# The combinations of the new state made on GpSimd instead of VectorE

**Trace summary.** How to read it: one execution, slowest core, us unless ns; L and a number is a source line. 1 busy time by engine, 2 the same in 40 slices (tenths; PEclk the granted TensorE clock), 3 DMA queues, 4 the chain that set the end, 5 groups by cost and what they waited for, 6 DMA issues and landing times.

```text
span 1028.3 us, 17396 instructions
## 1 busy us (share of the span) xinstructions
PE 991.8 (96%) x7189; PEld 586.3 (57%) x7189; DVE 657.1 (64%) x1116; ACT 577.3 (56%) x812; POOL 30.0 (3%) x52
## 2 busy tenths in 40 slices
PE   3979999999999999999999999999999999999998
PEld 2628999999954754654444444444444444444446
DVE  5797999999979683495347344553367234724456
ACT  5578799999581261282565236632655246523654
POOL 4021110000000000000000000000000000000000
PEclk9999999999999999999999999999999999999999
DMA  8920111230141040033003300240013201232002
GB/s 153 107 91 2 44 43 63 73 115 28 56 99 16 2 79 5 1 68 98 1 11 57 77 1 6 47 83 11 1 36 67 42 1 21 54 70 82 1 0 83
DMA packets 106889, 48.67 MB, mean 47 GB/s; under 512 B 90037, under 2 KB 103738, under 8 KB 105786
## 3 DMA queue, kind: packets, MB, share of 16 engines
q1 hardware_dynamic: 103738, 43.36, 17.0%
q0 software_dynamic: 2304, 4.20, 4.1%
q10 hardware_dynamic: 768, 0.00, 0.0%
HBM read 34.88 MB, written 4.26 MB: 38 GB/s over the span
## 4 chain that ended last, share of the span: by engine, by line
PE 76%; DVE 10%; ACT 2%; issue 1%; DVEq 0%; ACTq 0%
PE ps L830 22%; PE ps L818 15%; PE ps L822 15%; PE ps L572 11%; PE ps L623 4%; PE ps L756 4%; DVE arena L1495 3%; DVE arena L1482 2%; PE ps L713 1%; DVE arena L1427 1%; PE ps L733 1%; PE ps L966 1%; PE ps L627 1%; DVE arena L1433 0%; ACT arena L534 0%
## 5 line engine op out<-in xcount | busy, mean ns | idle before, releaser
L830 PE MATMUL ps<-arena 128*128 128x512 fp8e4 x1120 | 243.7, 379 | 2.0 <-issue 1.8
L1106 ACT ACTIVATE arena<-arena 128x2048 fp8e4<-128x2048 f32 x96 | 184.1, 1988 | 7.7 <-PE ps L756 6.0
L830 PEld LDWEIGHTS ps<-arena 128*128 128x128 f16 x1120 | 109.3, 98 | 134.7 <-issue 1.5
L818 PE MATMUL ps<-arena 128*128 128x512 f16 x720 | 175.0, 379 | 0.0
L822 PE MATMUL ps<-arena 128*128 128x512 f16 x720 | 175.0, 379 | 0.0
L756 PE MATMUL ps<-arena 128*128 128x132 f16 x2048 | 126.1, 222 | 4.2 <-DVE arena L1427 4.1
L756 PEld LDWEIGHTS ps<-arena 128*128 128x128 fp8e4 x2048 | 120.7, 98 | 6.2 <-issue 3.4
L818 PEld LDWEIGHTS ps<-arena 128*128 128x128 f16 x720 | 70.4, 98 | 85.0
L822 PEld LDWEIGHTS ps<-arena 128*128 128x128 f16 x720 | 70.4, 98 | 85.0
L572 PE MATMUL ps<-arena 128*128 128x512 fp8e4 x512 | 110.8, 379 | 0.0
L1229 ACT ACTIVATE arena<-ps,b_col 128x512 f32<-128x512 f32 x80 | 54.7, 684 | 67.1 <-PE ps L822 41.0
(11 more groups left out here) (161 smaller groups left out, 1006.4 us busy)
## 6 DMA issues: line engine op xcount, KB each, us to landing
arena<-source_scores SPq DMA_DIRECT2D x8, 1024.0 KB, 4.7
arena<-in_adj_t POOLq DMA_DIRECT2D x16, 256.0 KB, 20.5
arena<-arena SPq DMA_TRANSPOSE x160, 2.5
arena<-in_x SPq DMA_DIRECT2D x2, 1024.0 KB, 7.6
residual<-arena SPq DMA_DIRECT2D x1, 2048.0 KB, 7.7
arena<-residual SPq DMA_DIRECT2D x1, 2048.0 KB, 8.2
out<-arena SPq DMA_DIRECT2D x8, 256.0 KB, 2.2
arena<-in_l_r_t SPq DMA_DIRECT2D x3, 256.0 KB, 6.4
```

The source lines that it names most:

```text
L818: t_.matmul(PS[:, bank, :], WQG[gate][:, a, k, o], QT[:, b, k, c * CH:(c + 1) * CH], start=(first and k == 0 and a == b == 0), stop=False, ...
L830: mm = t_.matmul(PS[:, bank, :], left(i, s), right(i), start=(first and i == i0 and s == 0), stop=(i == i1 - 1 and s == 1), skip_group_che ...
L1106: a_.activation(MS[:, n % NM, :], SBC[h % 2], ACT.Relu, scale=BIG, bias=BIGS[:, h, t:t + 1], saturate=False).then_inc(y_act, 1)
```

**Old kernel.**

| what | value |
|---|---|
| median of three runs | 1031.33 us |
| the profiled execution's own time | 1030.16 us |
| its span in the trace | 1028.3 us |
| TensorE matmuls busy | 991.8 us (96%) |
| VectorE busy | 657.1 us (64%) |
| ScalarE busy | 577.3 us (56%) |
| GpSimd busy | 30.0 us (3%) |
| VectorE, the 32 low parts in the steps (L1824) | 22.0 us, mean 687 ns |
| VectorE, the 32 combinations in the steps (L1831, L1837, L1843, L1849) | 4 x 5.5 us, mean 684 to 693 ns |

**Task.**

```python
Af = A.astype(prop_state.dtype)
AfT = Af.T
state = prop_state
for _ in range(N_STEPS):                       # 5
    s_in = state @ in_W.T + in_b
    s_out = state @ out_W.T + out_b
    a_in = Af @ s_in
    a_out = AfT @ s_out
    a = jnp.concatenate([a_in, a_out, state], axis=-1)
    r = jax.nn.sigmoid(a @ r_W.T + r_b)
    z = jax.nn.sigmoid(a @ z_W.T + z_b)
    joined = jnp.concatenate([a_in, a_out, r * state], axis=-1)
    h_hat = jnp.tanh(joined @ h_W.T + h_b)
    state = (1.0 - z) * state + z * h_hat
out = jnp.tanh(state @ o1_W.T + o1_b) @ o2_W.T + o2_b
```

**Modification.** The combinations and their low parts in the first four steps move from VectorE's program, where they stood between the instructions of the gates, to a loop of their own at the end of GpSimd's program. Each keeps its waits, and their order among themselves is nearly kept; they now run beside VectorE's work. ScalarE still rounds the high parts, at the same places in its program. GpSimd waits at the start of a step for the six sums that read CF.

```diff
             pool.wait_ge(m_used, H * T)
             g.memset(NROW[:, :], 0.0).then_inc(bn_zero, 1)
+
+            def gates_mixed(step):
+                def state(k2, c):
+                    return SN[:, k2, c * CH:(c + 1) * CH]
+                def slot_free(n, slot):
+                    pool.wait_ge(mix_f, (step + 1) * 8 + n)
+                    before = max([m for m in range(n) if MIX_SLOT[m] == slot] + [-1]) + 1 + (step + 1) * 8
+                    pool.wait_ge(mix_hi, before)
+                    pool.wait_ge(mix_lo, before)
+                def mix_low(n):
+                    pool.wait_ge(mix_hi, (step + 1) * 8 + n + 1)
+                    g.tensor_tensor(CT[n][:, 1, :], CF[:, MIX_SLOT[n], :], CT[n][:, 0, :], ALU.subtract)\
+                        .then_inc(mix_lo, 1)
+                def mix_three(n, c):
+                    pool.wait_ge(new_f, step * (K * NC) + K * (c + 1))
+                    slot_free(n, MIX_SLOT[n])
+                    g.tensor_tensor(CF[:, MIX_SLOT[n], :], state(0, c), state(1, c), ALU.subtract).then_inc(mix_f, 1)
...
+                pool.wait_ge(u_sum, 6 * (step + 1))
+                mix_three(0, 0)
+                mix_low(0)
+                mix_one(1, 1)
+                mix_two(2, 1)
+                mix_low(1)
+                mix_low(2)
+                mix_four(3, 1)
+                mix_three(4, 2)
+                mix_low(3)
+                mix_low(4)
+                mix_one(5, 3)
+                mix_two(6, 3)
+                mix_low(5)
+                mix_four(7, 3)
+                mix_low(6)
+                mix_low(7)
+
+            for step in range(STEPS - 1):
+                gates_mixed(step)
...
                 reset(3)
                 update(2)
-                if step < STEPS - 1:
-                    mix_low(2)
-                    mix_four(3, 1)
                 if step == STEPS - 1:
                     output_low(0)
                 update(3)
-                if step < STEPS - 1:
-                    mix_one(5, 3)
-                    mix_two(6, 3)
-                    mix_low(5)
-                    mix_four(7, 3)
-                    mix_low(6)
-                    mix_low(7)
```

More of the change, by code:

```diff
@@ L482, in _, with mix_one, mix_two, mix_four @@
             g.memset(NROW[:, :], 0.0).then_inc(bn_zero, 1)
+            def gates_mixed(step):
[14 more added lines that the diff above has]
+                    g.tensor_tensor(CF[:, MIX_SLOT[n], :], state(0, c), state(1, c), ALU.subtract).then_inc(mix_f, 1)
+                def mix_one(n, c):
+                    pool.wait_ge(new_f, step * (K * NC) + K * (c + 1))
+                    slot_free(n, 0)
+                    g.tensor_tensor(CF[:, 0, :], state(1, c - 1), state(1, c), ALU.add).then_inc(mix_f, 1)
+                def mix_two(n, c):
+                    pool.wait_ge(mix_f, (step + 1) * 8 + n)
+                    slot_free(n, 1)
+                    g.tensor_tensor(CF[:, 1, :], CF[:, 0, :], state(0, c - 1), ALU.subtract).then_inc(mix_f, 1)
+                def mix_four(n, c):
+                    pool.wait_ge(mix_f, (step + 1) * 8 + n)
+                    slot_free(n, 0)
+                    g.tensor_tensor(CF[:, 0, :], state(0, c), CF[:, 1, :], ALU.subtract).then_inc(mix_f, 1)
+                pool.wait_ge(u_sum, 6 * (step + 1))
[15 more added lines that the diff above has]
+                mix_low(7)
@@ L1748, in state @@
                     return SN[:, k2, c * CH:(c + 1) * CH]
[L1750 to L1761, removed]
                 def bias(gate, c):
@@ L1771, in bias @@
                                 .then_inc(rz_deg, 1)
-                        if k2 == 0 and step < STEPS - 1:
-                            between(gate, c)
                 def reset(c):
@@ L1783, in reset @@
                     bias(1, c)
-                    if c == 3 and step < STEPS - 1:
-                        mix_two(2, 1)
                     for k2 in range(K):
@@ L1794, in update @@
                     bias(2, c)
-                    if c == 3 and step < STEPS - 1:
-                        mix_low(3)
-                        mix_low(4)
                     for k2 in range(K):
@@ L1813, in update @@
                                         HT[:, 0, k2, c * CH:(c + 1) * CH], ALU.subtract).then_inc(new_lo, 1)
[L1815 to L1849, removed]
                 reset(0)
```

**Estimate beforehand.** The prediction took TensorE to bound the kernel where the change acts. Work leaving VectorE gains nothing and later operands fit in the slack, so the terms sum to zero: 1031.3 us, range 1029.6 to 1033.2.

**After the run.** The edit hardly moved the run time (+0.24%).

The kernel with the change took 1032.89 us (median of 19 runs, 1032.57 to 1033.85) against 1030.57 us before (19 runs beside them, 1029.96 to 1031.9): ratio 1.0024, 95% interval 1.0018 to 1.0031. It is slower by 2.3 us. The profiled execution took 1032.93 us, its span 1031.0 us, 2.7 us above that of before.

The account below looks back on a forecast made before the run.

Parts of the forecast that it names:

- So the sum on the path is zero: On TensorE's path in the step ends: the change adds no time, since operands still arrive before TensorE asks for them.
- should be ready as early as before: Transposed combinations needed by the one weight load that waits for a DMA: ready by about 674.5 us, no later than before.
- a GpSimd slowed to 3 us: Rival: beside busy VectorE, ScalarE's copies come 3.6 us late in four steps, about 1046 us; slower by over 0.2%: 0.11.
- The 0.33 us for which a weight load waited: The one weight load that waits for a DMA in the kernel before: 0.33 us, read as the transposing queue's limit.
- TensorE bounds these steps: Last half of the span: TensorE's three matmul groups have no idle time in front, so only late operands move the end.
- taking 44.0 us off VectorE gained nothing: 64 instructions leave VectorE, 44.0 us of its time; TensorE waited for none of it, so no gain.
- The queue, not the makers of the combinations, is the tight place there: Transposed combinations before TensorE's weight load: limited by the transposing queue, not by the engines that make them.
- 1.25 was estimated: Each moved 512-column instruction on GpSimd: 1.25 us, against 0.69 us on VectorE.
- ScalarE's rounding of the last combination was to slip by 0.9 us: End of a step: ScalarE rounds about 0.9 us later; product 1's copies keep about 3 us before TensorE asks.

**Why the prediction was wrong.**

The forecast was no change, 1031.3 us, with a chance of 0.85 for staying within 0.2%, and the change made the kernel 2.3 us slower (1032.89 us, ratio 1.0024, interval 1.0018 to 1.0031). That the time lies inside the stated range, 1029.6 to 1033.2 us, is luck: no term of the prediction gives a loss of this kind.

- **The main cause.** GpSimd's combinations begin the moment a new state is written, which is also when VectorE makes the state's low f16 parts, a pair of instructions for each of the four chunks of 512 columns. Beside GpSimd the pair took 3.37 us instead of 1.30. The sync engine's queue of transposes begins the third chunk when its pair is done; it issued the last of that chunk's eight transposes 1.45 us later than before in the second step (2.3 us in the first), and TensorE loads their rows as weights. Before, TensorE had some 1 us to spare there in three of the four steps (an estimate) and none in the second. TensorE waited 1.16 us in the first step and 0.29 to 0.30 us in each of the next three; counted from step to step they grew by 1.34 and 0.46 us. With GpSimd held back until that one pair was done, the kernel took 1030.11 us, the time of before; with two useless GpSimd subtractions a step placed beside that pair in the kernel before, it took 1032.6 us.
- **The step that failed** is the conclusion that TensorE's weights come on time, "So the sum on the path is zero". It followed the combinations alone: those that the weight load needs "should be ready as early as before". So they were: the low part of number 4, the last of them, ended 8.8 us after the start of product 1 (674.66 + 1.26 - 667.13), against 9.1 us before (674.21 + 0.69 - 665.81). But the queue handles the third chunk in order, two transposes of the state's first half and then six of combinations, so its start hangs on the low parts of the state. The prediction took that start, and the length of what stayed on VectorE, as unchanged without a reason: it put the stretch at nothing, and the pair grew by 2.07 us. The only rival told was a GpSimd slowed to 3 us; its longest of these instructions took 1.8 us. The 0.33 us for which a weight load waited, which the prediction read, showed that in that step the queue had no time left.
- **What held.** TensorE bounds these steps, and taking 44.0 us off VectorE gained nothing. The queue, not the makers of the combinations, is the tight place there: when useless GpSimd work in the kernel before ran behind that pair and made combinations 3 and 4 late by 1.1 and 2.0 us, the time was 1030.34 us. A GpSimd instruction that nothing held took 1.26 us where 1.25 was estimated.
- **A term that was mis-sized without harm.** ScalarE's rounding of the last combination was to slip by 0.9 us. Measured from the last new state it slipped by 1.8 us (4.2 to 6.0 us), because of GpSimd's four instructions ahead of it two took 1.54 and 1.60 us, and the last began after a wait of 0.17 us. ScalarE's next work, the copies of product 1, still ended at 687.4 us, 2.6 us before TensorE needed them at 690.0 (686.57 + 16 x 0.217).
- **The warning stood in the trace of before.** In an early stage GpSimd runs products beside VectorE, both on data in SBUF, the core's own memory. Timeline of the kernel before, VectorE and GpSimd there:

```profile
96.73 1.25 DVE L1403 TENSOR_TENSOR arena<-arena 128x1056 f16<-128x1056 f32 x1
...
98.24 1.44 DVE L1495 TENSOR_TENSOR arena<-arena 128x512 int32<-128x512 int32 x1
99.61 2.12 DVE L1403 TENSOR_TENSOR arena<-arena 128x1056 f16<-128x1056 f32 x1
...
102.25 0.42 DVE L1433 TENSOR_REDUCE arena<-ps 128x132 f32<-128x264 f32 x1
...
106.69 0.67 DVE L1495 TENSOR_TENSOR arena<-arena 128x512 int32<-128x512 int32 x1
```

```profile
98.06 2.56 POOL L477 TENSOR_TENSOR arena<-arena 128x528 f32<-128x528 f32 x2 [21.92 <-DVE arena L1403]
101.81 3.47 POOL L477 TENSOR_TENSOR arena<-arena 128x528 f32<-128x528 f32 x2 [1.20 <-DVE arena L1403]
```

Begun while a GpSimd instruction ran, the instruction of line 1495 took 1.44 us and that of line 1403 2.12 us; away from it 0.67 and 1.25 us. The one that reads PSUM, the matmuls' result memory (L1433), took 0.42 us both while GpSimd ran and at other times. These durations would have put the stretch into the sum. The Trainium skill states it, in SBUF — State Buffer, "Who interferes with whom": a VectorE instruction with two inputs in SBUF contends with a GpSimd instruction that reads SBUF, the ports that they share are locked for one of the two at a time, and the order of issue decides which of them waits. These rows agree: 1.44 against 0.67 us for an instruction with two such inputs.

What stays open: the queue issued the eight transposes of the third chunk in 11.1 to 11.4 us in the four steps before and in 11.2 us in the first step after (563.13 to 574.36 us), but in 10.34 to 10.36 us in the three later steps after. Those 0.9 us are why the first step lost more (1.34 us against 0.46). What makes some of them longer was not tried.

**What to carry to other kernels.**

Work moved from VectorE to GpSimd is not free for what stays on VectorE. Look which of VectorE's instructions with two inputs in SBUF will now run at the same moment, price each of them up to about one GpSimd instruction longer (here 0.69 us became 1.64 to 1.81 beside instructions of 1.26), and follow the one of them that starts a queue or another engine. If the moved work has slack, let it wait until that instruction is done; here one wait gave all of the 2.3 us back. An engine that never idles may still have no time to spare in front of it: work out the slack of each link that the change touches, step by step, also of those whose code it leaves alone. Here a weight load's wait of 0.33 us in one step was the sign.

**What the runs showed of the hardware.**

The rows read as if the two engines took turns rather than sharing. In the second step of the changed kernel GpSimd's subtraction ran from 671.52 to 672.79 us; the pair of VectorE's low parts, issued 0.02 us after it, took 3.37 us. Of all 40 such low parts 28 took 1.64 to 1.81 us, and the other 12, ahead of which no GpSimd instruction had begun, 0.68 to 0.69. Where one instruction can be seen by itself, VectorE's end lies a fixed bit behind GpSimd's: GpSimd ended at 668.48 and VectorE at 669.03 (0.98 us long, begun in the middle), GpSimd at 675.92 and VectorE at 676.47 (1.64 us long, begun near the start), 0.55 us in both. GpSimd was held in its turn: its second subtraction, from 672.75 us, took 1.60 us instead of 1.26. Where VectorE began first, GpSimd alone was held: in the second step's first chunk a low part begun at 640.17 us took 0.69 us, and GpSimd's subtraction begun at 640.20 us took 1.79. It did not matter that the data had nothing in common: spare subtractions on constants stretched the pair to 3.48 us.
